# One unit normalised first, image 0's gates by tanh, an early Gelu table, image 1's logits ahead of slot 0, and repeated moving columns

## The edit

- The cell sums of images 0 and 1 repeat their 2 moving columns 40 times, the logits their 31 columns 4 times (fewer at the end of a bank); later tiles write over the copies. The `keep_busy(3)` calls in the attention are removed.
- The first moments of the normalisation cover unit 0 (4 tiles) alone; units 1 and 2 are normalised on ScalarE.
- Image 0's gates are computed as (1 + tanh(x/2)) / (1 - tanh(x/2)); image 1's second half of affinities, so far computed in that way, goes through Exp, and both its halves in slot 0. Gelu's table is loaded behind the projection.
- Image 1's cell sums stand earlier, its logits all ahead of the first layers. The first projection covers 3 rows of cells (5 before).
- w1 is split later: ScalarE's high part behind the second cell sums of image 1, the low part on GpSimd in two operations (one of VectorE before).
- VectorE copies the gate's columns before image 1's statistics.

```diff
+START_T = (0, TU, T)
+CELL_COPIES, LOGIT_COPIES = 40, 4
...
-                 + [(0, "SFT", 0), (0, "AFT", 0), (0, "SUPT", 0), (0, "AFT", 1), (0, "QKV", 0), (0, "AFT", 2),
-                    (0, "SCO", 0), (0, "AFT", 3), (0, "PRT", 0), (0, "HEA", 0), (0, "HET", 0), (0, "PRO", 0),
+                 + [(0, "SFT", 0), (0, "SUPT", 0), (0, "AFT", 0), (0, "QKV", 0), (0, "AFT", 1), (0, "SCO", 0),
+                    (0, "AFT", 2), (0, "PRT", 0), (0, "AFT", 3), (0, "HEA", 0), (0, "HET", 0), (0, "PRO", 0),
                     (0, "PRO", 1)] + [(0, "PIX", u) for u in range(UNITS)])
         then = {(0, "QKV", 0): [((1, "SF", 0), 0, 0, 2)], (0, "SCO", 0): [((1, "SF", 0), 0, 1, 2)],
-                (0, "PRO", 1): [((1, "SF", 1), 1, 0, 2)], (0, "PIX", 3): [((1, "SF", 1), 1, 1, 2)],
-                (0, "PIX", 4): [((1, "SF", 2), 0, 0, 1)],
-                (0, "PIX", 5): [((1, "SF", 3), 1, 0, 1), ((1, "CEN", 0), 0, 0, 1)],
-                (0, "PIX", 6): [((1, "LOG", 0), Y, 0, 1), ((1, "LOG", 1), SIDE, 0, 2)]}
+                (0, "HEA", 0): [((1, "SF", 1), 1, 0, 2)], (0, "HET", 0): [((1, "SF", 1), 1, 1, 2)],
+                (0, "PRO", 1): [((1, "SF", 2), 0, 0, 2)], (0, "PIX", 2): [((1, "SF", 2), 0, 1, 2)],
+                (0, "PIX", 3): [((1, "SF", 3), 1, 0, 1)], (0, "PIX", 4): [((1, "CEN", 0), 0, 0, 1), ((1, "LOG", 0), Y, 0, 1)],
+                (0, "PIX", 6): [((1, "LOG", 1), SIDE, 0, 1)]}
-        BETWEEN = [((1, "LOG", 1), SIDE, 1, 2)]
...
-            return (range(0, 5), range(5, G))[k]
+            return (range(0, 3), range(3, G))[k]
...
# GpSimd
+            pool.wait_ge(S["w_hi"], 4)
+            pool.tensor_scalar(w1_st, w1_st, WS, None, ALU.mult).then_inc(S["w1_taken"], 1)
+            pool.tensor_tensor(w1_b[0:C, :], w1_st, w1_a[0:C, :], ALU.subtract).then_inc(S["w1_low"], 1)
...
# ScalarE
+            def first_gate_tanh():
+                act.wait_ge(S["gate_shifted"], 1)
+                act.activation(ge[:], gl[:, 0, :, :], ACT.Tanh, scale=0.5).then_inc(S["gate_tanh"], 1)
+                act.wait_ge(S["gate_tanh"], 1)
+                act.activation(gden[:], ge[:], ACT.Copy, bias=1.0, scale=-1.0).then_inc(S["gate_tanh"], 1)
+            def normalise(r):
+                act.wait_ge(S["norm_ready"], 2)
+                act.wait_ge(S["xs_ready"], r)
+                for t in tiles(r):
+                    ins = act.activation(xs[:, t, 0:C - 1], xt[:, 0, t, 0:C - 1], ACT.Identity, bias=mr[:, t:t + 1],
+                                         scale=rstd2[:, t:t + 1])
+                ins.then_inc(S["xs_ready"], 1)
...
-            split_first_weights()
             first_attention()
             cells_summed(1, 0)
...
             heads_turned(0)
+            cells_summed(1, 1)
+            split_first_weights()
             for k in range(2):
                 projected(0, k)
                 projected_again(0, k)
-            for k in range(1, 4):
+            act.activation(scrap[:, 5:6], scrap[:, 0:1], ACT.Gelu)
+            for k in range(2, 4):
                 cells_summed(1, k)
             cells_centred(1)
             tokens_high(0, 0)
+            hidden_full(0)
+            normalise(1)
             tokens_high(0, 1)
-            gate_exponentials(0)
-            affinity_exponentials(1, 0)
-            act.activation(scrap[:, 5:6], scrap[:, 0:1], ACT.Gelu)
-            hidden_full(0)
-            hidden_high(0)
+            first_gate_tanh()
             hidden_full(1)
...
-                if i == 1:
+                if i == 0:
+                    normalise(2)
                     tokens_high(0, 2)
...
                     if i == 0:
-                        affinity_tanh()
+                        affinity_exponentials(1, 0)
+                        affinity_exponentials(1, 1)
...
# VectorE
+            def first_gate_quotient():
+                dve.wait_ge(S["gate_tanh"], 2)
+                gt.link(dve.reciprocal(gden[:], gden[:]))
+                dve.scalar_tensor_tensor(out=ge[:], in0=ge[:], scalar=1.0, in1=gden[:], op0=ALU.add, op1=ALU.mult
+                                         ).then_inc(S["gate_exp"], 1)
...
-            split_weights((0,))
             projected(0, 0)
             projected(0, 1)
             for r in range(G):
                 add_pixels(0, r)
                 pixel_statistics(0, r)
-                if r == 1:
+                if r == 0:
                     first_pixel_deviation(0)
                     normalise(0, 0)
-                    normalise(0, 1)
+                if r == 4:
+                    logits(1, 0)
             first_pixel_deviation(1)
             gate_logits(0)
-            logits(1, 0)
+            gate_ranks(0)
             affinity_shift(0)
-            gate_ranks(0)
+            first_gate_quotient()
             gate_sums(0)
             gate_weights(0)
-            low_part(0)
-            logits(1, 1)
-            affinity_shift(1)
...
                 add_expert(i)
+                if i == 0:
+                    logits(1, 1)
+                    affinity_shift(1)
+                if i == 1:
+                    affinity_sums(1, 0)
+                    affinity_sums(1, 1)
+                    affinities_scaled(1)
...
# TensorE
-                    ins = pe.matmul(place(v)[0:C, 2 * j:2 * j + 2], xt[0:n, b, t, 0:C], cellw[0:n, t, :], start=True,
-                                    stop=True)
+                    copies = CELL_COPIES if b < 2 else 1
+                    ins = pe.matmul(place(v)[0:C, 2 * j:2 * j + 2 * copies].rearrange("p (r c) -> p r c", c=2),
+                                    xt[0:n, b, t, 0:C], cellw[0:n, t, :].unsqueeze(1).to_broadcast([n, copies, 2]),
+                                    start=True, stop=True, skip_group_check=True)
...
+                        copies = min(LOGIT_COPIES, (BANK - at) // NLOG) if b < 2 else 1
...
                 side(v, part, parts)
-                if v[1] in ("SUPT", "PRT", "HEA", "HET"):
-                    keep_busy(3)
```

More of the change, by code:

```diff
@@ L241, in build @@
         ge = sb("ge", [PT, T, E])
+        gden = sb("gden", [PT, T, E])
         h32 = sb("h32", [128, 3, CH, UT])
@@ L340, in read_at @@
             return entry[0] if entry and entry[1] == entry[2] - 1 else None
-        visits = [(v, bank) for v, bank, part, parts in BEFORE + BETWEEN if part == parts - 1]
+        visits = [(v, bank) for v, bank, part, parts in BEFORE if part == parts - 1]
         ready_made = len(visits)
@@ L583, in _ @@
                     if b == 0 and slot == 1:
+                        deviation(2)
                         tokens_low(0, 2)
-                        deviation(2)
                     if own_unit(b, slot - 1) is not None:
@@ L732, in gate_exponentials @@
                 act.wait_ge(S["gate_shifted"], b + 1)
-                if b > 0:
-                    act.wait_ge(S["gate_ready"], b)
+                act.wait_ge(S["gate_ready"], b)
                 act.activation(ge[:], gl[:, b % 2, :, :], ACT.Exp).then_inc(S["gate_exp"], 1)
@@ L757, in hidden_full @@
                 if i < 3:
-                    act.wait_ge(S["weights_set"], 3)
+                    act.wait_ge(S["weights_set"], 2)
+                    act.wait_ge(S["w1_low"], 1)
                     act.wait_ge(S["w_hi"], 4)
@@ L781, in _ @@
             scale_weights()
+            super_turned(0)
             affinities_turned(0, 0)
-            super_turned(0)
             affinities_turned(0, 1)
-            split_first_weights()
-            affinities_turned(0, 2)
             first_attention()
             cells_summed(1, 0)
+            affinities_turned(0, 2)
+            probabilities_turned(0)
             affinities_turned(0, 3)
-            probabilities_turned(0)
             heads_turned(0)
+            cells_summed(1, 1)
+            split_first_weights()
             for k in range(2):
@@ L896, in affinity_shift @@
                                   ).then_inc(S["shifted"], 1)
[L898 to L903, removed]
             def affinity_sums(b, k):
@@ L997, in first_pixel_deviation @@
             def first_pixel_deviation(k):
-                t0, t1 = FIRST_T[k], FIRST_T[k + 1]
+                t0, t1 = START_T[k], START_T[k + 1]
                 m, rstd = mom2[:, :, t0:t1], rstd2[:, t0:t1]
@@ L1009, in normalise @@
             def normalise(b, r):
-                dve.wait_ge(S["norm_ready"], 2 * b + (1 if r < 2 else 2))
-                if b > 0:
+                dve.wait_ge(S["norm_ready"], 2 * b + (1 if r < (2 if b else 1) else 2))
+                if b == 0:
+                    dve.wait_ge(S["xs_ready"], r)
+                else:
                     dve.wait_ge(S["xhi_ready"], (b - 1) * G + r + 1)
@@ L1059, in gate_weights, with split_weights @@
                                          op1=ALU.mult).then_inc(S["gate_ready"], 1)
[L1061 to L1066, removed]
+            def split_weights():
+                dve.wait_ge(S["w_hi"], 2)
+                for hi, lo, src in ((b2_hl[0:1, :], b2_low[:], b2_st[:]),
```

(31 more changed lines are left out.)

16 lines of the change are left out of this document (4 added, 12 removed).

## What the kernel has to compute

```python
x = x + stoken(_ln_c(x))            # four images, 96 channels, 56 x 56 pixels, cells of 8 x 8
t = _to_tokens(x)
t = t + moe(_ln_t(t))               # 4 experts, top 2, 96 -> 384 -> 96
# stoken, per image:
sf   = cell means;  sf9 = unfold3(sf)                    # the 9 cells around each cell
aff  = softmax(pix . sf9 * scale)                        # per pixel over 9 cells
sft  = fold3(pix . aff) / (fold3(aff.sum) + 1e-12)
q, k, v = split(qkv_w . sft);  out = v . softmax(k^T q)  # 8 heads, 49 cells
out  = proj_w . out + proj_b
pix_out = unfold3(out) . aff
# moe:
probs = softmax(x @ gate_w + gate_b); keep the top 2 and divide by their sum
h = gelu(x @ w1 + b1);  y = h @ w2 + b2;  out = sum_e masked_e * y_e
```

## Baseline

| what | value |
|---|---|
| median of 3 runs | 479.98 us (479.69 to 481.36) |
| the profiled execution's own time | 484.26 us |
| its span | 482.4 us |
| PE busy | 472.0 us (98%) |
| DVE busy | 408.7 us (85%) |
| ACT busy | 337.5 us (70%) |
| POOL busy | 154.4 us |
| granted TensorE clock, 40 slices of 12.1 us, in tenths | 9658556999999... (9 to the end) |
| chain that ended last | PE 75%, DVE 12%, ACT 4%, DMA 3%, POOL 3% |

### Profiler output for the unedited kernel

How to read it: one execution, slowest core, us unless ns; L and a number is a source line. 1 busy time by engine, 2 the same in 40 slices (tenths; PEclk the granted TensorE clock), 3 DMA queues, 4 the chain that set the end, 5 groups by cost and what they waited for, 6 DMA issues and landing times.

```text
span 482.4 us, 13934 instructions
## 1 busy us (share of the span) xinstructions
PE 472.0 (98%) x5695; PEld 344.9 (72%) x5695; DVE 408.7 (85%) x1102; ACT 337.5 (70%) x321; POOL 154.4 (32%) x289
## 2 busy tenths in 40 slices
PE   9999999999999999999999999999999999999997
PEld 5898785777777787676677887677666666666666
DVE  7557697877989998988899988988899888899886
ACT  1026215668797867868877769778977977999983
POOL 4134020384044186313253382113271651111100
PEclk9658556999999999999999999999999999999999
DMA  8836013315220022625020022126110221042100
GB/s 241 299 120 183 9 35 71 75 40 94 58 60 18 1 52 54 134 47 115 15 54 18 5 51 52 34 50 120 34 26 18 52 51 36 24 77 52 26 18 22
DMA packets 65324, 30.63 MB, mean 63 GB/s; under 512 B 63230, under 2 KB 63366, under 8 KB 64869
## 3 DMA queue, kind: packets, MB, share of 16 engines
q1 hardware_dynamic: 64146, 27.45, 25.1%
q10 hardware_dynamic: 1114, 2.29, 1.4%
HBM read 12.33 MB, written 4.82 MB: 36 GB/s over the span
## 4 chain that ended last, share of the span: by engine, by line
PE 75%; DVE 12%; ACT 4%; DMA 3%; issue 3%; POOL 3%; SPq 0%; DVEq 0%; POOLq 0%; ACTq 0%
PE ps L1431 22%; PE ps L1461 17%; PE ps L1466 8%; PE ps L1276 6%; PE ps L1437 5%; PE ps L1289 5%; PE ps L1453 4%; DVE hl L1095 3%; DMA xt<-xtok 3%; DVE xt L1111 3%; PE ps L1369 2%; ACT h L764 2%; PE ps L1256 1%; DVE xs L1015 1%; PE ps L1414 1%
## 5 line engine op out<-in xcount | busy, mean ns | idle before, releaser
L764 ACT ACTIVATE h<-ps 128x1536 f32<-128x1536 f32 (+1 forms) x100 | 142.5, 1425 | 55.6 <-PE ps L1437 52.3
L1095 DVE TENSOR_TENSOR hl<-h,hh 128x1536 f16<-128x1536 f32 (+1 forms) x91 | 161.0, 1774 | 7.0 <-issue 6.7
L772 ACT CAST hh<-h 128x1536 f16<-128x1536 f32 (+1 forms) x91 | 133.3, 1465 | 2.9
L1111 DVE SCALAR_TENSOR_TENSOR xt<-ps,gl,xt 128x96 f32<-128x96 f32 (+1 forms) x400 | 99.8, 309 | 25.3 <-PE ps L1466 18.9
L534 POOL TENSOR_TENSOR x<-xs,x 128x384 f16<-128x384 f32 (+1 forms) x28 | 37.7, 1345 | 236.7 <-ACT x L728 236.7
L1461 PE MATMUL ps<-w_hi,hh 128*128 128x96 f16 x1092 | 104.5, 207 | 0.0
L1461 PE MATMUL ps<-w_lo,hh 128*128 128x96 f16 x1092 | 103.8, 206 | 0.0
L1461 PEld LDWEIGHTS ps<-w_hi,hh 128*128 128x128 f16 x1092 | 92.7, 98 | 11.0 <-issue 7.2
L1461 PEld LDWEIGHTS ps<-w_lo,hh 128*128 128x128 f16 x1092 | 94.1, 98 | 0.0
L1431 PE MATMUL ps<-xhl,w_b 128*128 128x512 f16 (+1 forms) x336 | 87.3, 357 | 0.0
L1431 PE MATMUL ps<-xhl,w_a 128*128 128x512 f16 (+1 forms) x336 | 87.0, 358 | 0.0
(11 more groups left out here) (168 smaller groups left out, 554.2 us busy)
## 6 DMA issues: line engine op xcount, KB each, us to landing
xch<-x SPq DMA_DIRECT2D x4, 1176.0 KB, 7.7
out<-xt SPq DMA_DIRECT2D x24, 192.0 KB, 2.4
xt<-xtok SPq DMA_DIRECT2D x4, 663.0 KB, 13.0
xt<-xtok SPq DMA_DIRECT2D x4, 612.0 KB, 11.2
h<-w ACTq DMA_DIRECT2D x2, 570.0 KB
h<-w ACTq DMA_DIRECT2D x1, 576.0 KB
xhl<-x SPq DMA_TRANSPOSE x28, 3.7
wqkv_sb<-wqkv ACTq DMA_DIRECT2D x1, 228.0 KB
```

The source lines that it names most:

```text
L764: act.activation(h32[:, i % 3, :, 0:width(i)], z, ACT.Gelu, scale=1.0 / WS).then_inc(S["h_ready"], 1)
L772: act.copy(hh[:, i % 3, :, 0:width(i)], h32[:, i % 3, :, 0:width(i)]).then_inc(S["hh_ready"], 1)
L1095: dve.tensor_tensor(hl[:, i % 2, :, 0:n], h32[:, i % 3, :, 0:n], hh[:, i % 3, :, 0:n], ALU.subtract).then_inc(S["hl_ready"], 1)
L1111: ins = dve.scalar_tensor_tensor(out=xt[0:n, b, t, 0:C], in0=ps[0:n, sum_bank(i), j * C:(j + 1) * C], scalar=gl[0:n, b % 2, t, e:e + 1], i ...
```

## Forecast, written ahead of the run

Image 0's preparation, up to about 83 us, was taken to delay 100 gapless slots of TensorE products, so the gain is their earlier start: 5 + 1 + 6.9 - 3 = 9.9 us, so 470 us, range 464.5 to 476.5.

## Measured

Run time went down by 1.3%.

| | before | after |
|---|---|---|
| median | 480.67 us (479.69 to 484.14, 4 runs) | 475.61 us (475.01 to 476.08, 4 runs) |
| ratio | | 0.9866, 95% interval 0.9818 to 0.9915 |
| the traced execution's own time, its span | 484.26, 482.4 us | 476.08, 474.2 us |
| mean granted TensorE clock in it | 0.943 | 0.977 |

The kernel became 5.1 us faster between the medians. The two traced executions differ by 8.2 us: the one of before was a long one of its kernel, with a lower mean clock than most others had (31 executions of it taken beside the first experiments lie between 478.92 and 485.63 us, with mean clocks from 0.961 down to 0.943). Times read from its rows are to be taken with that in mind.

A forecast was written before the change was run, and what follows sets the result against it.

The forecast's parts named there:

- The repeated columns bring 4.3 us in the logits: Image 0's logits: clock holds with 80 and 124 columns, so 56 passes save 76 ns each, 4.3 us.
- 3 us for the cell and super-token sums: Image 0's start: these sums could add 3 us, partly taken back by the affinity chain on VectorE, ScalarE and GpSimd.
- The first half, 6 us in all: Start up to image 0's first pixels: 5 us remain after the affinity chain's share, plus 1 us more.
- The 1 us for the removed idle products and the smaller first projection: Before the first pixels: no keep_busy and a smaller first projection give 1 us more.
- VectorE's own 23 us to the gate weights bound the second half: First pixels to first expert sum: VectorE's 23 us become the bound, removing most of 86.23 - 79.3 = 6.9 us.
- Three us for table loads and a lower clock in slot 0: Slot 0: two table loads around image 1's exponentials, and TensorE perhaps waiting at the lower clock, cost 3 us.

The follow-up runs named there:

- the first experiments: Follow-up runs, beginning with the kernel after with both copy counts at 1: 482.33 us, ratio 1.0011 to the kernel before.

## Afterwards

### Why the prediction was right in its direction and range, and the gain half of what it said

The main cause: the repeated columns keep TensorE at its upper clock level for more of the start. In the traced execution of the kernel after, the clock is at 1.00 from 10 us to 49.6 us; in that of before it is at 0.50 from about 16 to 39 us and again from 50 to 80 us. The cell sums took 4.60 us instead of 6.74, the logits' 56 passes 6.83 us instead of 11.07, with up to four times the moving columns. Without the repeated columns the kernel took 482.33 us, ratio 1.0011 (0.9981 to 1.0040) to the kernel before; with them it took 475.61 us, ratio 0.9866 (0.9818 to 0.9915). The whole gain hangs on them.

**The repeated columns bring 4.3 us in the logits.** Right in these two traces: 11.07 - 6.83 = 4.24 us. The argument was that back-to-back fp32 products of 102 columns had raised the clock by themselves in the kernel before. That the level follows recent activity is also what the Trainium skill says (TensorE: Matmul & The Clock Gate, What's actually happening), and the traces agree in part: 0.50 in 22 to 34 us before, 1.00 after. But in a traced execution of the same kernel after that took 478.88 us, the clock fell at 22.1 us and the logits took 11.49 us. That execution was still 4.4 us shorter than the traced one without the repeated columns (483.31 us, logits 11.07), which ran at 0.50 from about 45 to 79 us where this one ran at 1.00 from 46 to 59.7. So the logits are one part of what the columns bring. Beside them the prediction allowed 3 us for the cell and super-token sums, and nothing for the attention, the projection and image 1's first products.

**The first half, 6 us in all.** Close to the 6.7 us at the first pixels, but partly by luck. Up to the end of the projection the kernel after is 9.0 us ahead in the traces (45.92 us against 54.89), since the end of the attention and the projection (1.39 us instead of 2.54) run at the upper level too; then 2.3 us are lost, because ScalarE reads the projection 1.9 us late, at 47.8 us. It makes w1's high part first, and that waits for the load of w1. The 1 us for the removed idle products and the smaller first projection was not tested alone. The gain also needs more than the columns. The copies alone in the kernel before took 481.43 us, ratio 0.9995 (0.9967 to 1.0023), since a pause of 2.9 us for the gate's copy lost the clock ahead of the logits. Copies, gate's copy first and four idle products in the kernel before took 484.70 us: in the trace the clock held through the logits, but ScalarE waited 7.7 us in front of the attention for w1, whose load and subtraction were done at 46.1 us. That the later place of the w1 split, which the prediction gave no time to, lets the gain through is argued from that trace; it was not moved alone, and one of the six executions took 476.27 us with the old place.

**VectorE's own 23 us to the gate weights bound the second half.** This step failed: of 6.9 us only 1.1 came. By it the first expert sum was to come at about 73.3 us, and it came at 78.5. From first pixels to gate weights VectorE took 28.5 us, not 22.8: 2.8 us more in one copy, 2.1 us of waiting for the tanh, 1.1 us of new reciprocal and product, less 0.3 us elsewhere. The copy was held by GpSimd: it ended at 55.31 us, GpSimd's subtraction at 55.29 (52.19 + 3.10), and it took 0.17 us when the subtraction was put behind it. The Trainium skill has this as an exclusive lock on a port pair shared by the two engines (SBUF — State Buffer, SBUF: two separate sides); the trace agrees, with the 2.95 and 0.17 us just given. Yet VectorE was not the only bound. With the clock held and the copy back at 0.17 us it still took 28.9 us to the first expert sum, because VectorE then waited 2.97 us for the tanh instead of 2.14. And with the projection read first, the tanh first and w1's low part later, VectorE was 6.7 us ahead at the gates' reciprocal, and the first expert sum came only 2.2 us earlier (76.23 us), held by the turned unit 0, whose low parts waited behind GpSimd's 7.2 us on w1. In the kernel after, the path was TensorE's: image 1's logits at the lower level (7.24 us for the first 32 passes, 6.33 before the copies), its first layers, then ScalarE's Gelu, four normalised tiles and the tanh. Its first layer started at 68.67 us, only 2.7 us earlier than before. Why the clock fell to the lower level at 49.6 us is not shown. TensorE had waited 2.38 us for the projection's reading just before; but with the four idle products that wait was 0.64 us and the clock fell at 49.7 us.

**Three us for table loads and a lower clock in slot 0.** Mis-sized. The two loads stand there (1.28 us each, at 80.42 and 82.59 us), and nothing behind them moved: TensorE has no wait for ScalarE in these slots, the second layer of slot 1 starts 7.94 us earlier than before, the span ends 8.2 us earlier. So 5 + 1 + 6.9 - 3 = 9.9 us stood against 6.7 + 1.1 - 0 in the traces (8.2 us at the end of the span), and against 5.1 us between the medians.

**What the prediction did not see: executions differ by the clock.** It read all rows from a trace whose own time, 484.26 us, lay 4.3 us over the median of 479.98, and took them for the typical case. The traces differ by 8.2 us, the medians by 5.1. The kernel after has the same spread: in a second session six executions took 473.9 to 480.0 us, median 478.25, ratio 0.9875 (0.9824 to 0.9926), with mean clocks of 0.985 and 0.975 in the two short ones and 0.960 to 0.967 in the others. That median lies outside the range of 464.5 to 476.5 us; the first session's 475.61 lies inside it because all four executions were short ones, which was luck. The ratio is the same in both sessions, since the kernel before was longer too in the second (484.51 us). Filling the 0.7 us pause ahead of the logits with four idle products gave 473.46 us (472.65 to 475.23), ratio 0.9802 (0.9756 to 0.9847), and no long execution among six. Over all variants of the kernel after, 23 of 42 executions without the idle products have a mean clock of 0.968 or less, and 2 of 24 with them. So most of the spread, and about as much time as the change itself brought, sat around that pause.

**What stays open.** When the load of w1 arrives (39.2 to 43.0 us where GpSimd waited for it) moves the first pixels. It may compete with image 1's channels, whose load starts when image 0's logits end, now 6.6 us earlier; but the arrival differs by 3.3 us between traces in which that start is the same. An earlier place for w1's load was not tried. Nor is it shown why the clock fell in one execution and held in another. The pause ahead of the logits was nearly the same, 0.72 to 0.77 us, but not that ahead of the cell sums: without idle products it was 0.50, 0.60 and 0.79 us in the three traces that kept the clock through the logits, and 0.84, 1.08 and 1.47 us in the three that lost it; with idle products the clock held behind 1.30 us. No run changed that pause alone. No short execution of the kernel before (0.961, about 480 us) was traced, so where its clock stays up is not known. The later moves (tanh, projection, w1's low part) are sized by their traces alone, since the spread of the medians is larger than they are.

### What to carry to other kernels

Repeated moving columns can hold TensorE's clock at little cost while it is nearly full with loading the weights of fp32 products (in the old logits 3.8 of 4.0 us; at the lower level 198 ns a pass with 31 columns, 222 with 124). The pauses between such stretches matter as well: filling one of 0.7 us made the difference between medians of 473.5 and 478.3 us in one session. When an early stage gets faster, look at once for what the engines meet sooner than before, here the split of a weight that is still on its way, standing in ScalarE's order ahead of urgent work. Compare the traced execution's own time with the median before any row is priced: here they lay 4.3 us apart. Repeat the run of a kernel whose clock rises and falls.

### What the runs showed of the hardware

- A pass of fp32 with 31 columns and one with 124 differ little: 198 against 222 to 226 ns at the lower level (11.07 / 56; 12.45 / 56 and 7.24 / 32), and 122 ns with 124 columns at the upper level (6.83 / 56).
- VectorE's copy of 128 x 4 numbers, fp32 to int32, took 2.95 us while GpSimd's subtraction of 96 x 1536 ran, and 0.17 us without it; VectorE's operations with two tensors ran on beside GpSimd's scaling from 48.01 to 52.10 us (0.57 us for 128 x 400 at 49.82, as before; 0.16 us for 128 x 4 at 51.28, both tensors in SBUF).
- TensorE's clock fell at 22.1 to 22.7 us in three traced executions, though the pause of 0.7 to 0.8 us ahead of the logits was over by 20.3 to 20.9 us and TensorE was busy since; in three others it held with the same instructions up to there.
- The same load of w1 ended between 39.2 and 43.0 us in kernels that do not differ ahead of it but for idle products (read from the start of GpSimd's operation that waited for it).
